# Causal attention in double slots of two head pairs, with the projections and evictions placed anew

**Trace summary.** One profiled execution on the slowest core, in us unless ns is written; L12 is line 12 of the kernel. 1 busy time (PEld: TensorE's weight loads), 2 busy tenths in 40 slices (PEclk: granted clock), 3 DMA queues, 4 the chain that ended last, 5 costly groups with the idle time before them and its releaser, 6 DMA issues. The chain is left out here.

```text
span 1481.4 us, 21552 instructions
## 1 busy us (share of the span) xinstructions
PE 1116.1 (75%) x6674; PEld 810.4 (55%) x6674; DVE 1076.1 (73%) x2772; ACT 616.4 (42%) x1421; POOL 635.9 (43%) x748
## 2 busy tenths in 40 slices
PE   3763479999999689999635858322788848799997
PEld 3551356666666467888532525221344436588886
DVE  3556557777776689998885853594677658999987
ACT  1334646555555243444133533011355635345543
POOL 1220026666667666666340016370000047566664
PEclk9886589999999889999877989665799968899999
DMA  4250000000000001111053200008222011101012
GB/s 140 64 193 0 2 27 1 1 2 2 1 1 1 1 29 50 48 46 50 15 164 130 91 2 1 10 35 225 82 57 59 14 54 54 29 29 57 30 36 65
DMA packets 63018, 70.29 MB, mean 47 GB/s; under 512 B 8330, under 2 KB 45203, under 8 KB 62044
## 3 DMA queue, kind: packets, MB, share of 16 engines
q1 hardware_dynamic: 62924, 69.14, 15.4%
HBM read 54.47 MB, written 15.43 MB: 47 GB/s over the span
## 5 line engine op out<-in xcount | busy, mean ns | idle before, releaser
L1070 POOL CAST e_h_high<-e_h 128x512 fp32r<-128x512 f32 x288 | 255.9, 919 | 156.6 <-ACT e_h L1245 153.9
L1136 DVE TENSOR_TENSOR e_h_low<-e_h,e_h_high 128x512 fp32r<-128x512 f32 x288 | 251.7, 930 | 22.3 <-POOL e_h_high L1070 14.7
L1750 ACT ACTIVATE L_prob<-bank 128x512 f32<-128x512 f32 x192 | 112.5, 602 | 126.8 <-PE bank L1790 125.3
L1245 ACT ACTIVATE e_h<-bank,w_L_b 128x512 f32<-128x512 f32 x160 | 108.7, 691 | 116.5 <-PE bank L1269 116.4
L1719 DVE TENSOR_REDUCE L_nmax<-bank 128x2 f32<-128x512 f32 x192 | 123.1, 683 | 26.3 <-PE bank L1780 25.2
L782 POOL TENSOR_SCALAR ca_prob<-ca_prob,ca_rden 128x128 f32<-128x128 f32 x128 | 78.1, 610 | 112.4 <-DVE ca_rden L852 112.4
L1780 PE MATMUL bank<-L_ks,L_qs 128*128 128x256 bf16 x384 | 81.3, 299 | 58.3 <-DMA L_ks<-L_stack 48.8
L885 ACT ACTIVATE ca_prob<-ca_sm,ca_mx 128x128 f32<-128x128 f32 (+1 forms) x256 | 113.0, 446 | 15.3 <-DVE ca_mx L842 15.3
L783 POOL TENSOR_SCALAR ca_prob<-ca_prob,ca_rden 128x256 f32<-128x256 f32 x128 | 119.0, 930 | 0.0
L1245 ACT ACTIVATE e_h<-bank 128x512 f32<-128x512 f32 x128 | 76.4, 599 | 101.1 <-PE bank L1269 93.9
L1267 PE MATMUL bank<-e_x_high,e_first_high 128*128 128x512 f32 x288 | 116.2, 403 | 2.5 <-ACT e_h L1245 2.5
(11 more groups left out here) (346 smaller groups left out, 2473.4 us busy)
## 6 DMA issues: line engine op xcount, KB each, us to landing
e_gate_row<-e_gate_rows SPq DMA_DIRECT2D x64, 256.0 KB, 3.1
L_stack<-L_parts SPq DMA_DIRECT2D x48, 256.0 KB, 3.6
e_raw<-in_L_W SPq DMA_DIRECT2D x20, 256.0 KB, 3.8
L_qs<-L_stack SPq DMA_DIRECT2D x8, 432.0 KB
L_ks<-L_stack SPq DMA_DIRECT2D x8, 432.0 KB
L_qs<-L_stack SPq DMA_DIRECT2D x8, 396.0 KB
L_ks<-L_stack SPq DMA_DIRECT2D x8, 396.0 KB
e_raw<-in_L_up_w SPq DMA_DIRECT2D x8, 256.0 KB, 6.3
```

The costliest lines, as they stand in the source:

```text
L1070: nc.gpsimd.tensor_copy(h_high[n % 2][:, c, :], h[n % 2][:, c, :]).then_inc(high_r, 1)
L1136: nc.vector.tensor_tensor(h_low[n % 2][:, c, :], h[n % 2][:, c, :], as_f32(h_high[n % 2][:, c, :]), ALU.subtract).then_inc(low_r, 1)
L1245: nc.scalar.activation(h[n % 2][:, c, :], k.bank[UPS[(4 * n + c) % NU]][:], act_fn, bias=w["L3_b1"][:, u:u + 1] if bias else 0.0).then_inc ...
L1750: nc.scalar.activation(flat(prob[h % NP][:]), k.bank[BE[h % 2]][:], ACT.Exp, scale=SCALE).then_inc(ex_r, 1)
```

**Old kernel.**

| What | Value |
|---|---|
| Device time, median of 3 runs | 1490.6 us |
| Device time of the profiled execution | 1483.18 us |
| Span of the profiled execution | 1481.4 us |
| TensorE matmul busy over the span (PE) | 1116.1 us (75%) |
| VectorE busy (DVE) | 1076.1 us (73%) |
| ScalarE busy (ACT) | 616.4 us (42%) |
| GpSimd busy (POOL) | 635.9 us (43%) |
| Scores of the touched stage on TensorE, first to last start | 207.8 to 485.6 us |
| GpSimd scaling in that stage, two forms, mean of one | 610 ns and 930 ns |

**Computes.**

```python
def _L1_xattn_ref(queries, keys, values, WQ, bQ, WK, bK, WV, bV, WO, bO, source_seq_len):
    Q = jnp.einsum('bsd,hdk->bhsk', queries, WQ) + bQ[None, :, None, :]
    K = jnp.einsum('btd,hdk->bhtk', keys, WK) + bK[None, :, None, :]
    V = jnp.einsum('btd,hdv->bhtv', values, WV) + bV[None, :, None, :]
    scores = jnp.einsum('bhsk,bhtk->bhst', Q, K) / math.sqrt(Q.shape[-1])
    allowed = causal_ok[None, None, :, :] & pad_ok[:, None, None, :]
    attn = jax.nn.softmax(jnp.where(allowed, scores, NEG), axis=-1)
    heads = jnp.einsum('bhst,bhtv->bhsv', attn, V)
    return heads.transpose(0, 2, 1, 3).reshape(Bq, Sq, -1) @ WO + bO
# x = x + _L1_xattn_ref(_layernorm(x, axis=-1), ctx_1024, ctx_1024, ...)
```

**Modification.** The stage goes from slots of one pair to double slots of two pairs. In a double slot TensorE makes the transposes of pair `2d-4`, the query unit, the scores of pairs `2d` and `2d+1`, the transposes of pair `2d-3`, the key unit, the values of both pairs, and the value unit. The output projection goes into the first transposes' bank and gets semaphores of its own; behind it the query unit stands ahead of the transposes. ScalarE evicts the query units of all sequences but the first, between exponentials. The heads of two pairs leave PSUM in one copy. The buffers of probabilities go from 4 to 6.

```diff
-    KT, KV = 3, 4
-    NPR = 4
+    DOUBLES, PER, LAG = U // 2, PAIRS // 2, 2
+    NPR, NSM = 6, 4
...
+        for d in range(DOUBLES + LAG + 1):
+            s, j = d // PER, d % PER
+            plan[d] = [(Q_UNIT, s + 1, j), (K_UNIT, s + 1, j), (V_UNIT, s + 1, j)] if s + 1 < B else []
...
+            if s >= 1 and d % PER == 2 and s <= B:
+                plan[d].append((Y_UNIT, s - 1, 0))
...
+        bank_of = lambda unit: k.bank[TB[0] if unit[0] == Y_UNIT else OPENING[place[unit]] if place[unit] < OPENED else JB]
...
+                for d in range(DOUBLES + LAG + 1):
+                    back = 2 * (d - LAG)
+                    if after_y(d):
+                        vector_unit(v, plan[d - 1][-1])
+                    if 0 <= back < U:
+                        turned(back)
+                    if 1 <= d <= DOUBLES:
+                        reciprocals(2 * d - 1)
+                    if d < DOUBLES:
+                        masked(2 * d)
+                    if 0 <= back < U:
+                        turned(back + 1)
+                    if d < DOUBLES:
+                        masked(2 * d + 1)
+                    if 0 <= back < U:
+                        out_heads(d - LAG)
+                    if d < DOUBLES:
+                        reciprocals(2 * d)
...
+                if kind == Q_UNIT and s >= 1:
+                    act.wait_ge(shift_r, 2)
+                    act.wait_ge(unit_ps, place[unit] + 1)
+                    for c in range(2):
+                        ins = nc.scalar.activation(q[s % 2][:, 2 * j + c, :], bank_of(unit)[:, c * L:(c + 1) * L], ACT.Identity, bias=scaled_bias[:, 2 * j + c:2 * j + c + 1], scale=SCALE)
+                    ins.then_inc(unit_ev, 1)
...
+                for d in range(DOUBLES):
+                    for unit in projections(d)[:1]:
                         scalar_unit(act, unit)
...
+                    exponentials(2 * d, 0)
+                    for unit in projections(d)[1:2]:
+                        scalar_unit(act, unit)
+                    exponentials(2 * d, 1)
+                    exponentials(2 * d + 1, 0)
+                    for unit in projections(d)[2:]:
+                        scalar_unit(act, unit)
+                    exponentials(2 * d + 1, 1)
...
+                for d in range(DOUBLES + LAG + 1):
+                    back = 2 * (d - LAG)
+                    if 0 <= back < U and not after_y(d):
+                        transposes(back, d)
+                    for unit in projections(d)[:1]:
                         tensor_unit(pe, unit)
...
+                    if 0 <= back < U and after_y(d):
+                        transposes(back, d)
+                    if d < DOUBLES:
+                        scores(2 * d)
+                        scores(2 * d + 1)
+                    if 0 <= back < U:
+                        transposes(back + 1, d)
+                    for unit in projections(d)[1:2]:
+                        tensor_unit(pe, unit)
+                    if 0 <= back < U:
+                        values(back)
+                        values(back + 1)
+                    for unit in projections(d)[2:] + [unit for unit in plan[d] if unit not in projections(d)]:
                         tensor_unit(pe, unit)
```

More of the change, by code:

```diff
@@ L739, in stage_causal_attention @@
         bar_f, bar = one("bar_f", [P, 3 * P]), sb("bar", [P, 3 * P], 2)
-        sm = sb("sm", [P, 2, 3 * P], NPR)
+        sm = sb("sm", [P, 2, 3 * P], NSM)
         prob, pT = sb("prob", [P, 2, 3 * P], NPR), sb("pT", [P, 2, 3 * P], 2)
         mx, den, rden = sb("mx", [P, 2, 2], NPR), sb("den", [P, 2, 2], NPR), sb("rden", [P, 2, 2], NPR)
+        scaled_bias = one("scaled_bias", [P, PAIRS])
         empty, halves, shift = one("empty", [P, B]), one("halves", [P, B * T2]), one("shift", [P, B])
@@ L752, in stage_causal_attention @@
         start_up = [(kind, 0, j) for j in range(4) for kind in (Q_UNIT, K_UNIT)] + [(V_UNIT, 0, j) for j in range(4)]
[L753 to L764, removed]
+        for d in range(DOUBLES + LAG + 1):
+            s, j = d // PER, d % PER
+            plan[d] = [(Q_UNIT, s + 1, j), (K_UNIT, s + 1, j), (V_UNIT, s + 1, j)] if s + 1 < B else []
+            if d == 0:
+                plan[d].append((THROUGH_V, 0, 0))
+            if d == 1:
+                plan[d].append((THROUGH_O, 0, 0))
+            if s >= 1 and d % PER == 2 and s <= B:
+                plan[d].append((Y_UNIT, s - 1, 0))
+        in_turn = start_up + [unit for d in sorted(plan) for unit in plan[d] if unit[0] != Y_UNIT]
+        projections = lambda d: [unit for unit in plan[d] if unit[0] in (Q_UNIT, K_UNIT, V_UNIT)]
+        after_y = lambda d: d >= 1 and any(unit[0] == Y_UNIT for unit in plan[d - 1])
         place = {unit: n for n, unit in enumerate(in_turn)}
@@ L768, in stage_causal_attention @@
         OPENING = (0, 1, 2, 3, 0, 1, 2, 3, 4, 5, 6, 7)
-        bank_of = lambda unit: k.bank[OPENING[place[unit]] if place[unit] < OPENED else JB]
-        SLOTS = U + KV + 1
+        bank_of = lambda unit: k.bank[TB[0] if unit[0] == Y_UNIT else OPENING[place[unit]] if place[unit] < OPENED else JB]
         def pair(u):
@@ L792, in vector_unit @@
                 kind, s, j = unit
-                if kind == Q_UNIT:
+                if kind == Q_UNIT and s == 0:
                     v.wait_ge(unit_ps, place[unit] + 1)
@@ L796, in vector_unit @@
                         ins = nc.vector.tensor_scalar(q[s % 2][:, 2 * j + c, :], bank_of(unit)[:, c * L:(c + 1) * L], w["L1_bQ"][:, 2 * j + c:2 * j + c + 1], SCALE, ALU.add, ALU.mult)
-                    ins.then_inc(evicted(unit, open_q), 1)
+                    ins.then_inc(open_q, 1)
                 elif kind == THROUGH_V:
@@ L805, in vector_unit @@
                 elif kind == Y_UNIT:
-                    v.wait_ge(unit_ps, place[unit] + 1)
+                    v.wait_ge(y_ps, s + 1)
                     xs = k.x[:, s * T2:(s + 1) * T2, :]
-                    nc.vector.tensor_tensor(xs, xs, k.bank[JB][:, 0:L].rearrange("p (t d) -> p t d", t=T2), ALU.add).then_inc(unit_ev, 1)
+                    nc.vector.tensor_tensor(xs, xs, bank_of(unit)[:, 0:L].rearrange("p (t d) -> p t d", t=T2), ALU.add).then_inc(y_ev, 1)
             @block.vector
@@ L821, in _, with masked @@
                 nc.vector.tensor_tensor(shift[:], shift[:], empty[:], ALU.mult).then_inc(shift_r, 1)
+                nc.vector.tensor_scalar(scaled_bias[:], w["L1_bQ"][:], SCALE, None, ALU.mult).then_inc(shift_r, 1)
                 for unit in start_up:
                     vector_unit(v, unit)
[L824 to L829, removed]
+                def masked(u):
                         m = mx[u % NPR]
                         v.wait_ge(s_ps, u + 1)
-                        if u >= NPR:
-                            v.wait_ge(ex, u - NPR + 1)
+                        if u >= NSM:
+                            v.wait_ge(ex, u - NSM + 1)
                         if u % PAIRS == 0:
@@ L837, in _ @@
                             for a, b, j in ((0, P, 0), (P, 3 * P, 1)):
-                                ins = nc.vector.tensor_tensor_reduce(out=sm[u % NPR][:, o, a:b], in0=k.bank[SB[u % 2][0] + o][:, a:b], in1=bar[u // PAIRS % 2][:, a:b],
+                                ins = nc.vector.tensor_tensor_reduce(out=sm[u % NSM][:, o, a:b], in0=k.bank[SB[u % 2][0] + o][:, a:b], in1=bar[u // PAIRS % 2][:, a:b],
                                                                      scale=1.0, scalar=2 * NEG, op0=ALU.add, op1=ALU.max, accum_out=m[:, o, j:j + 1])
@@ L842, in _ @@
                         nc.vector.tensor_scalar(m[:], m[:], -1.0, None, ALU.mult).then_inc(mx_r, 1)
[L843 to L856, removed]
+                def turned(u):
+                    v.wait_ge(t_ps, u + 1)
+                    if u >= 2:
+                        v.wait_ge(o_ps, u - 1)
+                    nc.vector.tensor_copy(pT[u % 2][:], k.banks[:, TB[0]:TB[1], 0:3 * P]).then_inc(t_ev, 1)
+                def reciprocals(u):
+                    v.wait_ge(ex, u + 1)
+                    nc.vector.reciprocal(rden[u % NPR][:], den[u % NPR][:]).then_inc(rd, 1)
@@ new lines, in out_heads @@
+                def out_heads(d):
+                    s, p = pair(2 * d)
+                    v.wait_ge(o_ps, 2 * d + 2)
+                    nc.vector.tensor_copy(heads[s % 2][:, p:p + 2, :], k.bank[OB][:].rearrange("p (c l) -> p c l", c=2)).then_inc(o_ev, 1)
+                for d in range(DOUBLES + LAG + 1):
[16 more added lines that the diff above has]
+                        reciprocals(2 * d)
+                    if d % PER == 1 and d // PER + 1 < B:
+                        barred(v, order, d // PER + 1)
+                    for unit in plan[d]:
+                        if unit[0] != Y_UNIT:
+                            vector_unit(v, unit)
@@ L857, in _ @@
+                vector_unit(v, plan[DOUBLES + LAG][-1])
                 order.close()
@@ L860, in scalar_unit @@
                 kind, s, j = unit
```

(65 more changed lines are left out.)

**After the run.** The kernel now needs 0.98% less time.

| What | Before | After |
|---|---|---|
| Device time, median | 1491.16 us (4 runs, 1489.19 to 1493.07) | 1476.32 us (4 runs, 1475.85 to 1477.84) |
| Ratio after to before, 95% interval | | 0.9902 [0.9885, 0.9918] |
| Profiled execution, time and span | 1483.18 and 1481.4 us | 1476.48 and 1474.7 us |
| From one output projection to the next on TensorE | 36.73 us | 34.71 us |

The kernel became 14.8 us faster. The first experiment therefore profiles the same kernel again.

A forecast was written before the change was run, and what follows sets the result against it. The prediction took TensorE to bound the changed stage, its arithmetic unchanged, so only waits between groups could go. Its terms, -5.3 - 2.8 + 2.8 + 2 = -3.3 us, gave 1487 us, between 1477 and 1497.

The forecast's parts named there:

- the engine that bounds: In the changed stage, TensorE was taken as the bound, busy 34.66 us in 35 us of steady work.
- the size of standing side by side: On TensorE, scores after scores and values after values close up by an estimated 0.1 us each time, 2.8 us saved.
- The key unit's wait for the query unit's eviction: On TensorE, the key projection's wait for VectorE's eviction goes: 0.19 us per two pairs, 5.3 us over 28 double slots.
- The new tie between value eviction and query unit: First transposes alone separate value and next query projections in one bank; charged 0.1 us per double slot, 2.8 us.
- the exponentials ahead of the eviction: ScalarE's exponentials now stand before the value eviction; the reason given for charging 0.1 us per double slot.
- just fits: Value eviction ends at 345.92, transposes following the value projection at 345.95, so the eviction is done in time.
- ScalarE's added and VectorE's saved time are off the path: Per double slot, ScalarE's added 0.84 us and VectorE's saved 0.95 us were claimed not to affect the time.
- the last eight pairs: At the stage's end, without projections, stiffer order of two pairs and later reciprocals cost an estimated 2 us.
- the forecast's own sum: Whole kernel: -5.3 - 2.8 + 2.8 + 2 = -3.3 us.

The follow-up runs named there:

- The first experiment: The kernel before, unchanged, profiled and timed again: median 1491.09 us over 8 runs, ratio to before 0.9997, profiled span 1489.8 us.

**Why the prediction was wrong.**

The forecast was 1487 us, between 1477 and 1497, 3.3 us less than before; the kernel took 1476.32 us, 14.8 us less, ratio 0.9902 [0.9885, 0.9918]. The direction and the engine that bounds were right, the size was not.

**The main cause.** TensorE sets the pace of the stage, and the change makes its same work shorter: from one sequence's output projection to the next it takes 34.71 us instead of 36.73. By the distance from the start of each group to the start of the next, summed over one sequence:

| us per sequence on TensorE | Before | After |
|---|---|---|
| Scores | 7.58 | 6.05 |
| Values | 6.40 | 5.81 |
| Transposes | 5.99 | 6.32 |
| Query, key and value units | 11.96 | 11.83 |
| Output projection | 4.79 | 4.70 |

Two pairs' scores side by side and two pairs' values side by side are worth about 0.8 and 0.6 us of this, 1.4 of the 2.02 us; the key unit's wait that went is worth about 0.7; the transposes, behind which the query unit now waits, take back 0.3. The experiment bears it out: with the groups of one kind put apart again and all else kept, the sequence took 36.12 us and the kernel 1488.29 us, ratio 0.9966 [0.9953, 0.9979]. That its loss of 1.41 us per sequence equals the 1.4 is in part luck, for that order also stalls for 0.7 us behind a copy and saves the query unit's new wait; its groups of scores and of values, at 0.86 and 0.80 us each, show the cost by themselves.

**The step that failed: the size of standing side by side.** The forecast gave scores after scores and values after values "an estimated 0.1 us each time, 2.8 us"; 0.1 us for each of the two in 28 double slots would have been 5.6, so the sum took half. Measured, two scores went from 2 x 0.86 to 1.51 us and two values from 2 x 0.80 to 1.45 us: 0.21 + 0.15 = 0.36 us in each of 28 double slots, 10.1 us. The trace before held a hint: in 210 us weight loading sat idle 40 times ahead of scores, 10.5 us in all, and 46 times ahead of values, 7.7 us, with no releaser. Looking only for waits on another engine passes these by.

**The key unit's wait for the query unit's eviction, 5.3 us: right.** It went with the new order: the scores group that had it took 1.04 us, the others 0.86, which is 5.0 us over 28 double slots. It was not the evicting engine: with ScalarE evicting the query units in the old order, the key unit still stood 1.06 us behind the scores, and the kernel took 1494.7 us, ratio 1.0019. Too little work stood between two units of one bank.

**The new tie between value eviction and query unit, 2.8 us charged: too small, and for another reason.** In three of four double slots the query unit starts 0.85, 1.03 and 0.86 us after the transposes, against 0.71 us where nothing holds up the next group; in the fourth it stands ahead of them. That is 0.6 us per sequence, an estimated 4.3 us over seven. The forecast blamed the exponentials ahead of the eviction, but as a rule they held it up by only 0.03 us (it begins 1.20 us after the value unit instead of 1.17). It had read "just fits" from the modelled end of the transposes; the next group can start 0.71 to 0.75 us after they start, before that end and before the eviction is done.

**"ScalarE's added and VectorE's saved time are off the path": not in every slot.** With the query eviction given back to VectorE in the new order, just ahead of its mask, a sequence took 35.60 us and the kernel 1482.8 us, 6.5 us more than the kernel after. The loss is in one double slot of four, the one behind the output projection, where VectorE's copy and mask come due at once. So the engine is worth nothing in the old order and 0.89 us per sequence in the new, against this place for VectorE's eviction; other places weren't tried.

**What the forecast left out.** The output projection's own bank: with it back in the units' bank, a sequence took 35.56 us instead of 34.71, and the kernel 1479.65 us. And the last eight pairs cost nothing: from their first scores to the end of the last output projection it takes 41.99 us against 42.16; the forecast charged 2 us.

With the measured sizes put in (-5.0, -10.1, +4.3, nothing for the last pairs) the forecast's own sum would have been -10.8 us, near the 10.4 us that the steady part and the end of the stage gained.

The three losses (1.41, 0.89 and 0.85 us per sequence) add up to 3.15, more than the whole gain of 2.02: the parts aren't additive. Each seems to hold off a wait that the others would run into, but no run undid two of them at once. The larger number of probability buffers and the copy of two pairs' heads in one weren't tried by themselves.

**What stays open.** The steady part and the end of the stage account for 10.4 us. The rest, 4.7 us between a second profile of the kernel before (span 1489.8 us) and that of the kernel after, lies in the stage's first slots (2.84 us) and outside the stage (1.88 us). The first slots vary by 4.2 us between two profiles of the same kernel, with the granted clock at 1.00 in one and down to 0.50 in the other; whether the new order helps there isn't shown.

**What to carry to other kernels.**

Where TensorE is the bound and "busy" all the time, read the starts of its groups, not its busy share: a group that stands alone between groups of other shapes took 0.15 to 0.21 us more here than one behind its like, time that the profile counts as busy. Units that share one PSUM bank need more work between them than it takes until the first is evicted; here that was some 1.8 to 2.1 us from the unit's start, on VectorE and ScalarE alike. Relief of an engine that isn't the bound can still pay, as it did here, in the one slot where its works come due together; look for the slot with the longest distance, not at the mean.

**What the runs showed of the hardware that had not been expected.**

The scores use 64 of TensorE's rows, the values 64 of its columns, transposes and projections all of it (the shapes 64*128, 128*64 and 128*128 in the rows). Where nothing else is waited for, weight loading sits idle for 0.17 to 0.33 us ahead of a group of another shape, in most cases marked "issue", so that the profile shows no releaser; ahead of the second scores group of a double slot, of the same shape, it doesn't. Weight loads in the kernel after:

```profile
331.07 1.18 PEld L978 LDWEIGHTS bank<-ca_k,ca_q 64*128 64x128 f32 x16 [0.33 <-issue]
...
333.19 0.73 PEld L938 LDWEIGHTS bank<-ca_ctxT,w_L_WK 128*128 128x128 f32 x4
334.25 1.28 PEld L1002 LDWEIGHTS bank<-ca_pT,ca_v 128*64 128x64 f32 x16 [0.33 <-issue]
```

Sixteen score weights load in one stretch; the key unit, of the same shape as the transposes before it, has no idle time before it either; the values, of another shape, have 0.33 us. Idle weight loading isn't a sign of a change by itself, though: transposes behind the value unit, of its shape, show 0.24 and 0.29 us of it too. Before, two pairs went through seven changes of shape, now through four, and the order with the groups put apart goes through seven again.

The query unit, always the same four matmuls, shows the cost in steps. In the kernel after, behind the output projection and ahead of transposes, with no change of shape beside it, it takes 0.86 us to the next group's start (341.46 to 342.32). Between transposes and scores, with one change, it takes 0.96 us where the groups stand apart (363.60 to 364.56). Between values and scores, with two, it takes 1.06 us in the order of before (344.60 to 345.66, with ScalarE evicting). So each change costs some 0.1 us here, an estimate from these three. After a wait for its bank the query unit takes 1.06 us with one change too (330.01 to 331.07 in the kernel after), so the steps hold where it doesn't wait.

The Trainium skill, page "TensorEngine Tiling (Array Packing)", section "Key Properties", says that changing the tiling mode, and not just the tile, drains TensorE. The trace fits it: 0.86 us for a group of scores between groups of other shapes, 0.65 us for the second of two side by side. That it is the drain, and not another property of the boundary, was not measured by itself.
